# Decay and query rows added to the copied maps by POOL in place of TensorE's identity products

### Which function is being tuned?

```python
def step(S, inp):
    qt, kt, vt, at, gft = inp
    bs1 = jnp.einsum('bhk,bhkv->bhv', kt, S)
    S1 = S + at[..., :, None] * bs1[..., None, :]
    S2 = jnp.exp(gft)[..., None] * S1
    bs2 = jnp.einsum('bhk,bhkv->bhv', kt, S2)
    S3 = S2 + at[..., :, None] * bs2[..., None, :] + kt[..., :, None] * vt[..., None, :]
    o = jnp.einsum('bhk,bhkv->bhv', qt, S3)
    return (S3, o)
```

### Which lines change?

The identity products are gone, and each map product opens its own PSUM region. ScalarE copies the maps without decay and query rows; POOL adds these, 128 x 768 float32 in each half, in place in `mb`, and TensorE waits for POOL's semaphore where it waited for ScalarE's. `gq` is loaded in halves, to the partitions of the maps' rows, by four transfers in a period in place of one. The eight chunks of a half are spread over three steps as 3, 3 and 2. The copies of saved states, also POOL's, are put between the adds.

```diff
--- before.py
+++ after.py
@@ -725,7 +725,7 @@
     tt = sb("tt", [P, PU, MI])
     ld2 = sb("ld2", [P, PU, 2 * HD])
     rc2 = sb("rc2", [P, PU * RWQ])
-    gq2 = sb("gq2", [P, PU * RWQ])
+    gq2 = sb("gq2", [P, 2, 2, RB * RWQ])
     ysb = sb("ysb", [P, 2, RB * RWQ])
     mb = sb("mb", [P, PU, 2, RWQ])
     eye = sb("eye", [P, 2 * HD])
@@ -766,7 +766,8 @@
     lanes, lanes_free = sem("lane_banks_full"), sem("lane_banks_free")
     solved, tt_ready = sem("solved"), sem("inverse_ready")
     y_full, y_read = sem("y_full"), sem("y_read")
-    m_full, m_read = sem("maps_full"), sem("maps_read")
+    m_full, m_read, m_done = sem("maps_full"), sem("maps_read"), sem("maps_ready")
+    decay_in = [sem(f"decay_and_queries_in{half}") for half in range(2)]
     s_full, s_done = sem("state_full"), sem("state_ready")
     o_ready, swapped, saved, save_steps = sem("outputs_ready"), sem("state_swapped"), sem("states_saved"), sem("save_steps")
     states_made = sem("states_made")
@@ -869,11 +870,19 @@
 
             def load_maps(c, p, out_q):
                 jo = c * NP + p
-                w = PU * RWQ
                 sp.wait_ge(m_full, 2 * jo + 1)
                 settle(sp, passed_sp)
                 sp.dma_start(ld2[:].rearrange("p u x -> p (u x)"), scratch["lv"][bass.ds(c, 1), :, p, :].rearrange("a p x -> p (a x)")).then_inc(maps_in, 16)
-                sp.dma_start(gq2[:, 0:w], scratch["gq"][bass.ds(c, 1), :, p, 0:w].rearrange("a p x -> p (a x)")).then_inc(maps_in, 16)
+
+            def load_decay(c, p, half):
+                jo = c * NP + p
+                sp.wait_ge(m_done, 2 * jo + half + 1)
+                settle(sp, passed_sp)
+                first = half * RB * RWQ
+                for e in range(2):
+                    rows = slice(e * 2 * HD, e * 2 * HD + HD)
+                    sp.dma_start(gq2[rows, half], scratch["gq"][bass.ds(c, 1), :, p, first:first + RB * RWQ]
+                                 .rearrange("b (a e r) x -> e r (b a) x", a=2, e=2)[e]).then_inc(decay_in[half], 16)
 
             def out_o(c, p):
                 n = (c - NOQ) * NP + p
@@ -896,6 +905,7 @@
                         settle(sp, passed_sp)
                     load_y(i - 2, 0)
                     load_maps(i - 2, 0, out_q)
+                    load_decay(i - 2, 0, 0)
                 for p in range(NP):
                     if make:
                         if p + 2 < NP:
@@ -907,7 +917,10 @@
                     if out:
                         if p + 1 < NP:
                             load_y(i - 2, p + 1)
+                        load_decay(i - 2, p, 1)
+                        if p + 1 < NP:
                             load_maps(i - 2, p + 1, out_q)
+                            load_decay(i - 2, p + 1, 0)
                         if out_q and p:
                             out_o(i - 2, p - 1)
                         elif out_q and i - 2 > NOQ:
@@ -975,20 +988,31 @@
                     .then_inc(weights_made, 1)
             pool.wait_ge(weights_made, KD + 1)
 
-            def body(i, has_q, make, solve, out, out_q, next_q):
-                if not out:
-                    return
-                c = i - 2
+            def shift_states(c):
                 pool.wait_ge(swapped, c + 1 + 1)
-                settle(pool, passed_pool)
                 for k in range(NG - 1):
                     src_t = save[:, k + 1] if k + 2 < NG else save_in[:]
                     pool.tensor_copy(save[:, k], src_t).then_inc(save_steps, 1)
                     pool.wait_ge(save_steps, c * (NG - 1) + k + 1 + 1)
-                    settle(pool, passed_pool)
                 pool.sem_inc(saved, 1)
 
-            run(pool, body, lambda: body(ITEMS + 2, True, False, False, True, True, None))
+            def add_decay(c, p, half):
+
+                jo = c * NP + p
+                pool.wait_ge(decay_in[half], (jo + 1) * 32 + 1)
+                pool.wait_ge(m_read, jo * 2 + half + 1 + 1 + 1)
+                us = slice(half * RB, (half + 1) * RB)
+                maps = mb[:, us].rearrange("p u a x -> p a u x")
+                pool.tensor_tensor(maps, maps, gq2[:, half].rearrange("p a (u x) -> p a u x", x=RWQ),
+                                   ALU.add).then_inc(m_done, 1)
+
+            for c in range(ITEMS):
+                for p in range(NP):
+                    for half in range(2):
+                        add_decay(c, p, half)
+                    if p == 1:
+                        shift_states(c)
+            shift_states(ITEMS)
 
         @block.scalar
         def _(act):
@@ -1131,10 +1155,10 @@
 
         @block.vector
         def _(dve):
-            for t in (lqx, rr[1], vm, rec, gq):
+            for t in (lqx, rr[1], vm, rec, gq, gq2):
                 dve.memset(t[:], 0.0).then_inc(states_made, 1)
-            dve.wait_ge(states_made, 5 + 1)
-            for s, credit in ((src_free, 2), (exps, 1), (lanes_free, 3), (aq_free, 1), (rows_ready, 1), (s_done, 1), (m_read, 1),
+            dve.wait_ge(states_made, 6 + 1)
+            for s, credit in ((src_free, 2), (exps, 1), (lanes_free, 3), (aq_free, 1), (rows_ready, 1), (s_done, 1), (m_read, 1), (m_done, 1),
                               (stored_o[1], 16 * HG)):
                 dve.sem_inc(s, credit)
             dve.wait_ge(setup, 1 + 1)
@@ -1143,9 +1167,9 @@
 
                 dve.wait_ge(late, 1 + 1)
                 dve.memset(psP[:], 0.0).then_inc(states_made, 1)
-                dve.wait_ge(states_made, 6 + 1)
+                dve.wait_ge(states_made, 7 + 1)
                 dve.tensor_copy(states, by_side(scur[:, 0])).then_inc(states_made, 1)
-                dve.wait_ge(states_made, 7 + 1)
+                dve.wait_ge(states_made, 8 + 1)
                 dve.sem_inc(late, 1)
 
             def front(i, p):
@@ -1288,11 +1312,11 @@
 
             Y_AT = {0: (0, 4), 1: (4, 4), 2: (8, 4), 3: (12, 4)}
             PRODUCTS_AT = {4: (0, 3), 5: (3, 3), 6: (6, 2), 10: (8, 3), 11: (11, 3), 12: (14, 2)}
-            MAPS_AT = {7: (0, 0, 0), 8: (0, 0, 4), 9: (0, 4, 4), 13: (1, 0, 0), 14: (1, 0, 4), 15: (1, 4, 4)}
+            MAPS_AT = {7: (0, 0, 3), 8: (0, 3, 3), 9: (0, 6, 2), 13: (1, 0, 3), 14: (1, 3, 3), 15: (1, 6, 2)}
 
             def advance(jb, k, out_q):
                 if k % RB == 0:
-                    pe.wait_ge(m_read, jb * 2 + k // RB + 1)
+                    pe.wait_ge(m_done, jb * 2 + k // RB + 1)
                     settle(pe, passed_pe)
                 pe.wait_ge(s_done, jb * PU + k + 1 + 1)
                 settle(pe, passed_pe)
@@ -1344,23 +1368,19 @@
                             last.then_inc(y_full, 1)
 
                     def map_products(half, first, n):
-                        if n == 0:
+                        if first == 0:
                             if half == 0:
-                                pe.wait_ge(maps_in, jo * 32 + 32 + 1)
+                                pe.wait_ge(maps_in, jo * 16 + 16 + 1)
                                 settle(pe, passed_pe)
                                 pe.wait_ge(y_read, jo + 1 + 1)
                                 settle(pe, passed_pe)
                             pe.wait_ge(m_read, jo * 2 + half + 1 + 1)
                             settle(pe, passed_pe)
-                            for h, (r, side) in enumerate(zip(heads, sides)):
-                                x = h // 2 * 512
-                                nc.tensor.matmul(psM[side, x:x + RB * yw], eye[r], gq2[r, half * RB * yw:(half + 1) * RB * yw],
-                                                 start=True, stop=False)
                         for u in range(first, first + n):
                             for h, (r, side) in enumerate(zip(heads, sides)):
                                 x = h // 2 * 512 + u * yw
                                 last = nc.tensor.matmul(psM[side, x:x + yw], ld2[r, half * RB + u], ysb[r, half, u * yw:(u + 1) * yw],
-                                                        start=False, stop=(u == RB - 1))
+                                                        start=True, stop=True)
                         if first + n == RB:
                             last.then_inc(m_full, 1)
```

### What did one profiled run look like?

One profiled execution on the slowest core, in us unless ns is written; L12 is line 12 of the kernel. 1 busy time (PEld: TensorE's weight loads), 2 busy tenths in 40 slices (PEclk: granted clock), 3 DMA queues, 4 the chain that ended last, 5 costly groups with the idle time before them and its releaser, 6 DMA issues. The chain is left out here.

```text
span 3989.8 us, 216208 instructions
## 1 busy us (share of the span) xinstructions
PE 3421.1 (86%) x96308; PEld 2322.1 (58%) x96308; DVE 2421.7 (61%) x4274; ACT 1915.0 (48%) x4641; POOL 647.8 (16%) x321
## 2 busy tenths in 40 slices
PE   6999999999434999999999988888889888887878
PEld 3443344444234777777776766766767676665643
DVE  5555535344587977787786796867768677720023
ACT  4655645455222555555544545545545554433234
POOL 4667655556300000000000000000000000000000
PEclk9999999999666999999998999989889898867568
DMA  3333323332453654655554554645546465422223
GB/s 116 109 110 120 130 86 127 100 107 99 138 180 106 216 196 172 213 197 174 204 184 167 197 188 164 205 146 190 167 152 207 150 196 172 144 79 82 69 77 105
DMA packets 334634, 592.89 MB, mean 149 GB/s; under 512 B 93491, under 2 KB 178783, under 8 KB 334293
## 3 DMA queue, kind: packets, MB, share of 16 engines
q1 hardware_dynamic: 329433, 582.60, 44.5%
q10 hardware_dynamic: 4988, 7.76, 0.6%
HBM read 279.53 MB, written 277.17 MB: 140 GB/s over the span
## 5 line engine op out<-in xcount | busy, mean ns | idle before, releaser
L1006 ACT ACTIVATE c_scur<-c_psP 128x64 f32<-128x64 f32 x2047 | 457.4, 223 | 1133.4 <-PE c_psP L1307 605.3
L1302 PE MATMUL c_psP<-c_scur,c_mb 64*32 64x64 f32 (+1 forms) x16512 | 795.2, 217 | 151.8 <-ACT c_scur L1006 74.8
L1302 PEld LDWEIGHTS c_psP<-c_scur,c_mb 64*32 64x32 f32 x16512 | 526.4, 113 | 454.5 <-issue 365.3
L1329 PE MATMUL c_psD<-c_lqx,c_rr 32*32 32x48 f32 x16384 | 445.6, 217 | 175.9 <-DVEq L1205 152.7
L1329 PEld LDWEIGHTS c_psD<-c_lqx,c_rr 32*32 32x32 f32 x16384 | 347.0, 112 | 234.8 <-issue 191.4
L986 POOL COPY c_save<-c_save 128x64 f32<-128x64 f32 x34 | 10.6, 313 | 2693.0 <-ACTq L1013 2690.2
L834 DVE TENSOR_TENSOR c_tmp<-c_tl 128x120 f32<-128x120 f32 (+14 forms) x480 | 408.0, 850 | 54.6 <-DVE c_rec L1224 40.5
L1329 PE MATMUL c_psC<-c_lqx,c_r 32*32 32x24 f32 x16384 | 408.7, 190 | 11.6 <-issue 11.6
L836 DVE TENSOR_TENSOR c_tl<-c_tl,c_tmp 128x120 f32<-128x120 f32 (+14 forms) x480 | 408.5, 851 | 16.6
L1362 PE MATMUL c_psM<-c_ysb,c_ld 32*64 32x48 f32 x16384 | 380.0, 234 | 0.5 <-issue 0.5
L1342 PE MATMUL c_psY<-c_rc,c_tt 32*32 32x48 f32 x16384 | 322.2, 223 | 55.8 <-DMA c_rc<-rec_scr 44.3
(11 more groups left out here) (198 smaller groups left out, 5201.2 us busy)
## 6 DMA issues: line engine op xcount, KB each, us to landing
lv_scr<-c_lv SPq DMA_DIRECT2D x128, 512.0 KB, 6.0
c_ld<-lv_scr SPq DMA_DIRECT2D x128, 512.0 KB
gq_scr<-c_gq SPq DMA_DIRECT2D x128, 384.0 KB, 7.0
rec_scr<-c_rec SPq DMA_DIRECT2D x128, 384.0 KB, 4.8
c_rc<-rec_scr SPq DMA_DIRECT2D x128, 384.0 KB, 3.7
c_gq<-gq_scr SPq DMA_DIRECT2D x128, 384.0 KB
c_src<-src_scr SPq DMA_DIRECT2D x64, 656.0 KB, 6.2
c_src<-src_scr SPq DMA_DIRECT2D x64, 528.0 KB, 6.0
```

What stands on the lines that cost most here:

```text
L1006: act.activation(by_side(scur[:, (k + 1) % 2]), states, ACT.Copy).then_inc(s_done, 1)
L1302: last = nc.tensor.matmul(psP[rows, 2 * HD * a + v.start:2 * HD * a + v.stop], mb[side, k, a, 0:HD], scur[side, k % 2, v], start=True, sto ...
L1329: last = nc.tensor.matmul(ps[r, o:o + n], rr[k][r, u], lqx[r, u, x:x + n], start=True, stop=True)
```

### How long did it take before?

| | |
|---|---|
| median of 3 runs | 3999.11 us |
| the profiled execution | 3991.56 us |
| its span | 3989.8 us |
| PE, matmul | 3421.1 us busy, 86% |
| PEld, weight load | 2322.1 us, 58% |
| DVE | 2421.7 us, 61% |
| ACT | 1915.0 us, 48% |
| POOL | 647.8 us, 16% |
| mean granted TensorE clock | 0.883 of full speed |

### What happened to the run time?

Slower: a run takes 2.2% more time than it did.

The changed kernel takes 4090.05 us (median of 4 runs, 4077.85 to 4106.31); the kernel before, run beside it, 3999.77 us (3997.14 to 4016.53). The ratio is 1.0219, with a 95% interval of 1.0168 to 1.027: it is slower by 90 us. The profiled execution took 4106.31 us, the longest of its four; the kernel before was profiled in one of 3991.56 us, shorter than its four here. So the two traces differ by 115 us (spans of 4104.6 and 3989.8 us), more than the medians do.

What follows compares the result with a forecast made beforehand. TensorE was taken as fullest, with VectorE (147 of 200 us) setting nearly all periods with the longest solve rounds; +96, +18 and -35 gave +79 us, less some slack: 4065 us, range 3930 to 4150.

Steps and rivals of the forecast that it cites:

- TensorE's saving: Chunk stage: two identity groups of 0.87 us leave each period, about 1.3 us gained, 165 us if TensorE alone set the time.
- What POOL's add takes: Two 128x768 adds on POOL per period, 1.7 us each, hidden because the maps are needed six steps later.
- How long VectorE is held: Chunk periods: VectorE stands still under POOL's adds, up to 3.4 us, say 2.8, raising its 14.4 us per period to 17.2.
- the sign of it: Trace before: a 128x4 VectorE operation took 1.68 us and ended with POOL's, taken as VectorE standing still under POOL's add.
- From VectorE to the end: +12 us for each of 8 items with queries, +3 for each of 6 without, -35 in the two last passes: +79 us.
- The rival: Adds fall where VectorE waits anyway or hardly hold it; most of TensorE's saving stays, 3870 us; chance of faster 0.24.

### Why was the prediction right?

The kernel was forecast at 4065 us, slower, because POOL's adds would hold VectorE; it took 4090.05 us, 2.2% more than before. **The main cause is that POOL's adds of 128x768, which read SBUF, hold VectorE's operations with two SBUF inputs: such an operation of 0.42 us took 2.04 us and ended just after the add.** The number came out near partly by luck: several terms of the sum were off, and their errors nearly cancelled. With all of the change kept and only that add made 128x2, the kernel took 3898.67 us in place of 4090.05, and VectorE's busy time was 2421 in place of 2640 us (2422 before the change). With the adds alone put into the kernel before, in spare tiles that nobody waits for, it took 4172.95 in place of 3998.36 us. With fills of a spare tile for the same time in place of the adds, VectorE's busy time stayed at 2419 us.

- **TensorE's saving.** The forecast was 1.3 us in each of 128 periods, 165 us, if TensorE alone set the time. With the identity products gone, no adds on POOL and the loads as before, the kernel took 3861.95 us, with a ratio of 0.9665: 134 us less, or 1.05 us a period in the mean. But it was 10 us over the six passes of the loop (48 periods) that run a state and make an item without queries, and 84 us over the eight (64 periods) that make one with queries. In that kernel the wait for the rows `c_rc`, which come late when VectorE is late, rose from 44.3 to 90.9 us.
- **What POOL's add takes.** Scaled from a 128x2048 add of 4.51 us, 1.7 us was forecast; it took 1.96 us in the mean and 1.80 at least. It was right that the add itself is hidden, or nearly so: two fills of 0.95 us in its place, which read nothing, left the kernel 1.5% faster than before (3930.57 us).
- **How long VectorE is held.** Forecast were 2.8 us in a period; the busy time grew by 219 / 128 = 1.7 us in the mean, by 119 / 48 = 2.5 us in the passes without queries and 91 / 64 = 1.4 us in those with queries. Of the adds' 502 us, 219 fell on VectorE: some meet it idle, some under an operation with one input. The three transposes of a period, with one input each, keep their times:

```profile
L1246 DVE STREAM_TRANSPOSE c_lv<-c_l 128x512 f32<-128x512 f32 x86 | 60.5, 704 | 0.0
L1233 DVE TENSOR_TENSOR c_re<-c_r,c_ff 128x256 f32<-128x256 f32 x86 | 58.6, 682 | 0.0
L1248 DVE STREAM_TRANSPOSE c_rec<-c_re 128x512 f32<-128x512 f32 x86 | 57.6, 670 | 0.0
L1247 DVE STREAM_TRANSPOSE c_lv<-c_vm 128x512 f32<-128x512 f32 x86 | 57.5, 669 | 0.0
```

  These are groups of the kernel after from 1500 to 3300 us; before, the transposes took 703, 669 and 668 ns, and the two-input `c_re` 418 ns, where it now takes 682. The first phase gave the sign of it in the trace before: there a 128x4 operation lasted 1.68 us and ended with an add of POOL. That one has a single input in SBUF and was held, so a single input does not free every operation; why it was held and the transposes are not, no run here shows. The Trainium skill, "SBUF — State Buffer", section "SBUF: two separate sides", says that the shared pair of ports is locked for the whole instruction, and that a VectorE operation with two SBUF inputs takes part "only against a GpSimd op that reads SBUF". The traces of the chunks agree on both: held under an add, 2.04 us for 0.42, and not under fills as long, where the mean of the solve's operations is 850 ns as before.
- **From VectorE to the end.** The forecast was +114 us over the periods in which VectorE makes operands, and -35 us in the two last passes, where only TensorE's saving counts. In the traces, the time from the first to the last of VectorE's products of the decay rows grew from 2362.0 (3433.3 - 1071.3) to 2515.6 us (3589.7 - 1074.1), +154 us; from there to the last load of `c_rc` it fell from 341.4 to 310.3 us, -31 us, and to the end of the span by 42 us in all. The +114 were made up wrongly: +12 us for each of eight passes with queries and +3 us for each of six without (96 and 18). Measured were 73 us, 9 in each, and 81 us, 13.5 in each. The forecast had 22 us of hold in each pass (8 x 2.8) and let only 3 us of it come through where there are no queries, the rest going to slack and to TensorE's saving; that saving was 10 us in all six passes, and VectorE was held 119 us. The way it takes is the one named: a late VectorE holds SyncE's in-order queue, the next period's rows come late, and TensorE's waits for them rise to 161.7 us. TensorE also loses at the lower of its two clocks, 1.2 GHz in place of 2.4, on which it works behind such waits (the granted clock is 0.50 of full speed behind one of 8.22 us, and 32 products take 0.86 us in place of 0.54): from 1400 to 3300 us the mean granted clock is 0.87 of full speed, 0.94 before, and 0.93 with the identity products alone gone.
- **What was left out of the sum.** The four loads in a period in place of one, and POOL's hop between ScalarE and TensorE, got no price. With both kept and the add made tiny the kernel took 3898.67 us, 37 us more than with TensorE's saving alone. In the traces nearly all of this lies in the passes with queries, most of it in two of them at a lower granted clock. Which of the two it is was not tried. The forecast was 25 us low; a sum with this term in it, and nothing else changed, would have been high by 12.
- **The rival,** that the adds would fall where VectorE waits anyway and the time end at 3870 us, is refuted by the 175 us that the same adds cost in the kernel before; but its time was near that of the kernel without them, 3898.67 us.

In sum, from the ratios to the kernel before: -134 us for TensorE's saving, +40 for loads and hop, +181 for the add's size, +87 together; from the medians -136, +37 and +191, +92 together. That the add costs this by its reads rests on the fills, which take as long and leave VectorE's busy time where it was; by their median the reads make some 160 of the 191 us, and the other 30 lie within the fills' own scatter.

### What carries over to other kernels?

Before moving an elementwise operation with SBUF inputs to an idle POOL, look at what VectorE does meanwhile: where VectorE is busy three quarters of the time, much of it with two-input operations, each microsecond of POOL's adds cost it 0.44 us here, however early the result is there. The sign can be read in the trace before: look for a tiny VectorE operation that is far too long for its size and ends with POOL's beside it. And ask of the second-fullest engine how near it is to the first, stage by stage: here the same saving on TensorE was worth 10 us in 48 periods and 84 us in 64 others, and the 48 lost more by the whole change (81 us) than the 64 (73 us).

### What did the runs show that was not expected?

- The hold depends on what POOL does, not on how long it is busy: 487 us of fills left VectorE's busy time at 2419 us, 493 us of adds in spare tiles raised it to 2690 us.
- The same adds held VectorE longer in the kernel before (268 us, 1.05 a time) than in the changed one (219 us, 0.85 a time); the cost in time was about the same, 175 and 181 us.
- Taking 252.6 us of products from TensorE lowered its busy time by only 94.4 us in the changed kernel and by 175.8 us where neither adds nor loads in halves came with it. Of the 77 us missing in the latter, 53 are the map products (380.0 us before, 433.1 there), and not by the clock, since one of them takes 234 ns in both: a half's products stand in three groups of 0.56, 0.56 and 0.45 us in place of two of 0.68 us at the higher clock. In the changed kernel the lower clock adds to this; the products behind the waits for `c_rc` went from 322.2 to 356.4 us and from 223 to 239 ns.
- In the six passes without queries TensorE's granted clock was 0.99 of full speed with the identity products, 0.94 with them gone and nothing added, and 0.88 in the changed kernel.
